# A fused MoE, attention and FP4 network on one core: every product of the PSUM ring as a step of one bank

## The chip, the cores and the metric

The kernel runs on one core of a Trainium2 chip. The metric is the device time of one execution in microseconds; the median of three runs of the kernel before is 1781.5 us (1780.8 to 1783.6). Engines are called as the profile calls them: PE (TensorE), ACT (ScalarE), DVE (VectorE), POOL (GpSimd) and SP.

## What is computed

Eight sequences of 512 tokens with 256 features pass two layers, in float32:

```
x1  = x + L(moe(x))                      # L: linear 256x256 with LoRA and bias
moe = sum over the top 2 of 8 experts + a shared one (two of 128 here)
      expert: (leaky(x Wg) * (x Wu)) Wd, hidden width 128
out = x1 + ffn(attention(x1))
attention: layer norm, 16 query heads, one key/value head of 64 plus a null key,
           l2-normalised q and k, relative bias table, causal softmax, Wout, layer norm
ffn: fp4(x) Wgate, Wup -> silu(gate)*up, width 704 -> fp4 -> Wdown
```

The bias table, all weight folding and quantisation are done once at the start.

## The kernel before

**Data.** Tokens lie in four tiles of 128 (t = 0 to 3). Per sequence PE makes: 8 transposes of x (kind XT), the router (RT), ten experts, each a gate and an up product of 512 columns in three high/low passes (E) and a down product for four token tiles (D); then the head of the attention (NT transposes of the normalised x, KV, KT, Q for each tile, QT transposes of queries), 64 head tiles (S scores, T transposes of the probabilities, PV products with the values), and for each token tile the tail WN, WO (output projection), XQ, GU (gate and up in two halves of 352 columns), HT (six transposes of the hidden values) and DN. A letter r behind a kind (Er, Dr, NTr, XTr, HTr) is the work on ACT or DVE that reads its result; Qc, Qe, Qs and Qr are the steps that copy, square, sum and normalise the queries, SI and SU are the two steps behind GU, LN2 reads WO, XF and HF are quantisation chains on DVE, OE the output of four heads. WT, WD and WM prepare weights once in the first section.

**PSUM.** Scores take two banks, probs_t one and attn_out one. The other four banks are the ring (`ring`, two tensors of two banks). Each ring product takes the next place in a strict rotation. `ONE_BANK` (line 114) lists the kinds with one bank; all others take an aligned pair (`banks_of`, line 539), and skip a bank when the place is odd. `unit` (line 1489) makes PE wait for `ring_freed` of the earlier holders of its banks; the reader increments that semaphore when it is done. So the pair of an expert is given back only after its last reader on DVE, `expert` (line 1792): ACT makes 0.01 times the gate (line 1373), DVE takes the maximum (1798) and multiplies with the up product (1800). `add_expert` (line 1803) adds a down product of four tiles to the tokens and frees its pair.

**Order.** Each engine runs its steps in an order that `schedule` (line 549) plans when the program is built: a list scheduler with a cost for each part of a step (`parts`, line 84: a letter for the engine and a time), a latency between engines (`latency`, line 531), the dependences of `after` (line 155) and a number for each step in `WANTED` that breaks ties between steps that can start at the same time. There are five sections: the first sequence's experts and attention head with the weight preparation; the loop body, in which one sequence's attention runs together with the experts and the head of the next one and the tail of the one before; and the sections that fill and empty this pipeline. `offset` (line 122) says to which neighbour a step belongs. The loop's plan is the same in every pass.

**One transposed tile.** `prob_transposes` (line 1623) writes the single bank probs_t, so each T waits for the copy (Tr, line 1423 on ACT or 1914 on DVE) of the one before. When nothing else is put between two of them, PE waits for the copy.

The line that ties a pair together, and the planner's key:

```
    at = (at + 1) // 2 * 2 % BANKS
    return at, at + 1
...
            key = (start, not urgent, target[s], s)
```

Of the kernel before, what the change touches and what calls it, by code (L numbers as in the profile page):

```python
# [37 lines left out]
P = 128  # L38
# [35 lines left out]
WGRP = 4  # L74
# [9 lines left out]
def parts(kind, i):  # L84
    w = i // H + 1
    return {

        "LX": "D3", "XT": "T.93", "XTr": "A.9 V1.14", "XB": "G2.3", "RT": "T2.6", "RTr": "V3.5 A.2", "RW": "V1.8",
        "E": "T2.8", "Er": "A.6 V1.35", "D": "T1.73", "Dr": "V1.57" if i < NE else "V1.14",

# [3 lines left out]

        "S": f"T{(.5, .56, .78, 1.02)[min(2 * i // H, TT - 1)]}", "M": f"V{.13 + .133 * w}", "X": f"A{.28 + .107 * w}", "T": f"T{.109 * w}",
        "Tr": f"A{.05 + .107 * w}/V{.065 + .133 * w}", "PV": f"T{.43 + .43 * (i * PG // H + 1)}",

        "NL": "V.08 A.1", "DE": "V.42 A.32", "RB": "A.3", "OE": "V.3",

        "WN": "T.11", "WNr": "A.16", "WO": "T3.9", "WOr": "V.82 G.46", "LN2": "V.45",  # L100
        "XF": f"V{F4X_TIMES[i % F4X]}", "XQ": "T.22", "XQr": "A.26", "GU": "T2.37", "SI": "A.5 V.46", "SU": "V.46",
        "HF": f"V{F4H_TIMES[i % F4H]}", "HT": "T.65", "HTr": "A.72", "KEEP": "G.97", "DN": "T2.6", "DNr": "V.34",
        "ST": "D3",


        "WF": f"V{2 * F4H_TIMES[i % F4H]}", "WT": "T.9", "WTr": "A.9", "WD": "T.87", "WDr": "A.9", "WM": "T3.5", "WMr": "A.9",
    }[kind]
# [6 lines left out]
ONE_BANK = {"QT", "WO", "XQ", "DN", "RT", "KT", "WN"}  # L114
# [7 lines left out]
def offset(kind, i):  # L122


    if kind in A_KINDS or kind in HEAD_KINDS and (kind[0] != "Q" or i < (2 if kind in ("QT", "QTr") else 1)):
        return 1
    behind = {"T": SLOTS - 1, "Tr": SLOTS - 1, "PV": GROUPS - 1, "NL": GROUPS - 1, "DE": GROUPS - 1, "RB": GROUPS - 1,
              "OE": GROUPS - 1,
              "XF": F4X * (TT - 1), "HF": F4H * (TT - 1), "GU": 2 * (TT - 1), "SI": 2 * (TT - 1), "SU": 2 * (TT - 1), "KEEP": TT}
# [16 lines left out]
def counts():  # L146
    return {"LX": 1, "XT": 1, "XTr": 1, "XB": 1, "RT": 1, "RTr": 1, "RW": 1, "E": NX, "Er": NX, "D": NX, "Dr": NX,
            "MK": 1, "VC": 1, "LN": 1, "LNX": 1, "NT": 2, "NTr": 2, "KV": 1, "KVr": 1,
            "KN": 1, "KX": 1, "KT": 1, "KTr": 1, "Q": TT, "Qc": TT, "Qe": TT, "Qs": TT, "Qr": TT, "QT": 2 * TT, "QTr": 2 * TT, "S": SLOTS // 2,
            "M": SLOTS, "X": SLOTS, "T": SLOTS, "Tr": SLOTS, "PV": GROUPS, "NL": GROUPS, "DE": GROUPS, "RB": GROUPS,  # L150
            "OE": GROUPS, "WN": TT, "WNr": TT, "WO": TT, "WOr": TT, "LN2": TT, "XF": TT * F4X, "XQ": TT, "XQr": TT, "GU": 2 * TT,
            "SI": 2 * TT, "SU": 2 * TT, "HF": TT * F4H, "HT": TT, "HTr": TT, "KEEP": TT, "DN": TT, "DNr": TT, "ST": TT}


def after(kind, i):
# [7 lines left out]
    if kind in ("E", "Er", "D", "Dr"):  # L163
        k = place(i)
        earlier = lambda kind, by: [(kind, EXPERTS[k - by])] if k >= by else []
        if kind == "E":
            return [("XTr", 0)] + earlier("E", 1) + earlier("D", HIDS)
        if kind == "Er":
            return [("E", i)]
        if kind == "Dr":  # L170
            return [("D", i)] + earlier("Dr", 1)
        return [("Er", i), ("RW", 0), ("XB", 0), ("WMr", k // WGRP)] + earlier("D", 1) + (
            [("KEEP", 2), ("KEEP", 3)] if k == NX - 1 else [])
    return {
        "WF": [("WF", i - 1)] if i else [], "WTr": [("WT", i)],
        "WT": [("WF", (min(i // 2, 2) + 1) * F4H - 1), ("D", EXPERTS[-1])] + ([("WT", i - 1)] if i else []),
        "WD": [("WM", i - 1)] if i else [], "WDr": [("WD", i)], "WM": [("WDr", i)], "WMr": [("WM", i)],
        "LX": [("MK", 0)], "XT": [("LX", 0)], "XTr": [("XT", 0)], "XB": [("XTr", 0)], "RT": [("XTr", 0)],
        "RTr": [("RT", 0)], "RW": [("RTr", 0)],
        "VC": [("PV", GROUPS - 1)], "LN": [("Dr", EXPERTS[-1])],  # L180
        "LNX": [("LN", 0), ("Qs", 3)], "NT": [("LNX", 0), ("Q", 3)], "NTr": [("NT", i)],
        "KV": [("NTr", 0), ("NTr", 1), ("Qr", 3)], "KVr": [("KV", 0), ("VC", 0)], "KN": [("KVr", 0)],
        "KX": [("KN", 0)], "KT": [("KX", 0), ("S", SLOTS // 2 - 2)], "KTr": [("KT", 0), ("S", SLOTS // 2 - 1)],
        "Q": [("NTr", 0), ("NTr", 1), ("KV", 0)] + ([("QT", 2 * i - 1)] if i > 1 else []),
        "Qc": [("Q", i)], "Qe": [("Qc", i)], "Qs": [("Qe", i)], "Qr": [("Qs", i), ("NL", (4 * i - 5) % (4 * TT))],
# [15 lines left out]
        "GU": [("XQr", i // 2)] + ([("GU", i - 1)] if i % 2 else []),  # L201
        "SI": [("GU", i)], "SU": [("SI", i)], "HF": ([("HF", i - 1)] if i % F4H else []) + [("SU", i // F4H * 2), ("SU", i // F4H * 2 + 1)],
        "HT": [("HF", i * F4H + F4H - 1)], "HTr": [("HT", i)], "KEEP": back("ST", i, 2, TT) if i else [],
        "DN": [("HTr", i), ("KEEP", i)], "DNr": [("DN", i)], "ST": [("DNr", i)],
# [3 lines left out]
def ahead(kind, i):  # L208


    if kind in ("E", "Er", "D", "Dr"):
        k = place(i)
        return [(kind, EXPERTS[k - 1])] if k else []
# [1850 lines left out]
```

## Time and profile before

| what | us |
|---|---|
| median of three runs | 1781.5 |
| the profiled execution | 1781.75 |
| its span, first to last instruction | 1779.9 |
| PE busy | 1605.2 |
| DVE busy | 1303.3 |
| ACT busy | 872.9 |
| POOL busy | 178.6 |

The transposes of x (line 1500) start a pass of the loop; their starts at 371.7, 572.7, 773.8, 974.8, 1173.7 and 1374.4 us cut the span into stretches of 198.9 to 201.1 us. Before 87.3 us weights are prepared, up to 189.9 us the first sequence's experts and attention head run, from 1575 us on only the last sequence is left, and from 1726 us its last token tile goes through the tail. Idle time of PE in a stretch is its length less PE's busy time; the view of waits names who ended it. Where a matmul's start follows the start of the one before at the group's usual distance, nothing was lost between them, even where the lengths overlap.

### The profile page before, as it was taken

The numbers are of one execution on the slowest core, as the hardware profiler recorded it, in microseconds if no ns is written. First come the engines' busy times: TensorE is split into PE (matmuls) and PEld (weight loads), VectorE is DVE, ScalarE is ACT, GpSimd is POOL, SyncE is SP. The second block draws the span as 40 slices with busy tenths as digits, with TensorE's granted clock in tenths as the row PEclk, the third lists the DMA queues.
The fourth block names the chain that finished last, engine by engine and source line by source line (L and its number), as shares of the span: only waits on it lengthen the run. The fifth ranks groups of instructions, "written<-read, shape, count | busy, mean of one in ns | idle before, by whom it ended". The sixth has DMA issues, their size and how long they took to land. (4 is left out here: it accounts for less than half of the span.)

```text
span 1779.9 us, 28633 instructions
## 1 busy us (share of the span) xinstructions
PE 1605.2 (90%) x9332; PEld 1136.7 (64%) x9332; DVE 1303.3 (73%) x3778; ACT 872.9 (49%) x2323; POOL 178.6 (10%) x149
## 2 busy tenths in 40 slices
PE   2487899999999999999999999999999999998785
PEld 2275667767766776667766776667766776665553
DVE  3595687877777777767777877777777877777663
ACT  1122445555466445555466445555466445565540
POOL 1000100020001100020001100020001100020000
PEclk9699899999999999999999999999999999999997
DMA  6491000000000000000000000000000000000000
GB/s 177 90 126 54 13 1 4 4 16 4 4 4 16 1 4 4 4 16 4 4 4 16 1 4 4 4 16 4 4 4 15 1 4 4 4 4 4 4 4 6
DMA packets 24407, 29.50 MB, mean 17 GB/s; under 512 B 2814, under 2 KB 19238, under 8 KB 24262
## 3 DMA queue, kind: packets, MB, share of 16 engines
q1 hardware_dynamic: 21632, 23.86, 6.2%
q10 hardware_dynamic: 2054, 2.11, 0.5%
q8 instruction: 77, 1.26, 0.3%
q0 software_dynamic: 576, 1.71, 0.3%
q14 instruction: 68, 0.56, 0.1%
HBM read 18.23 MB, written 9.44 MB: 16 GB/s over the span
## 5 line engine op out<-in xcount | busy, mean ns | idle before, releaser
L1419 ACT ACTIVATE sb_late<-sb_late,sb_minus_max 128x512 f32<-128x512 f32 (+3 forms) x512 | 284.9, 557 | 149.3 <-DVE sb_minus_max L1909 143.4
L1909 DVE CUSTOM_DVE_ANT_0 sb_late<-scores,sb_toeplitz,sb_null_s 128x512 f32<-128x512 f32 (+3 forms) x512 | 270.6, 546 | 92.5 <-PE scores L1621 52.2
L1423 ACT ACTIVATE sb_late<-probs_t 128x512 f32<-128x512 f32 (+3 forms) x445 | 196.0, 440 | 241.7 <-PE probs_t L1631 217.9
L1631 PE MATMUL probs_t<-sb_ident,sb_late 128*128 128x128 f32 x1280 | 233.1, 280 | 35.7 <-ACT sb_late L1423 31.5
L1631 PEld LDWEIGHTS probs_t<-sb_ident,sb_late 128*128 128x128 f32 x1280 | 151.2, 141 | 97.1 <-issue 64.1
L1643 PE MATMUL attn_out<-sb_late,sb_values 128*64 128x256 f32 x1280 | 167.1, 390 | 4.5 <-DVE sb_late L1943 2.8
L1533 PE MATMUL ring<-sb_down_w,sb_hidT 128*128 128x256 f32 x640 | 157.2, 389 | 6.0 <-DVE sb_hidT L1800 5.9
L1533 PEld LDWEIGHTS ring<-sb_down_w,sb_hidT 128*128 128x128 f32 x640 | 117.8, 192 | 29.3 <-DVE sb_hidT L1800 8.4
L1320 POOL TENSOR_TENSOR sb_qss<-sb_qss,sb_minus_half 128x16 f32<-128x16 f32 x32 | 93.0, 2906 | 379.4 <-DVE sb_qss L1878 378.8
L1660 PE MATMUL ring<-sb_wout_w,sb_late 128*128 128x256 f32 x512 | 123.3, 397 | 0.0
L1643 PEld LDWEIGHTS attn_out<-sb_late,sb_values 128*64 128x64 f32 x1280 | 81.5, 136 | 62.2 <-issue 28.2
L1590 PE MATMUL ring<-sb_wq_w,sb_xnT 128*128 128x512 f32 x256 | 118.3, 606 | 1.4 <-DVE sb_q_low L1895 1.4
L1621 PE MATMUL scores<-sb_k_high,sb_q_high 64*128 64x512 f32 (+3 forms) x512 | 110.9, 430 | 0.0
L1660 PEld LDWEIGHTS ring<-sb_wout_w,sb_late 128*128 128x128 f32 x512 | 100.0, 200 | 15.2 <-issue 1.5
L1373 ACT ACTIVATE sb_hidT<-ring 128x512 f32<-128x512 f32 x80 | 47.6, 596 | 117.4 <-PE ring L1522 117.3
L1693 PE MATMUL ring<-sb_fd_w,sb_late 128*128 128x256 f32 x384 | 93.5, 395 | 3.8 <-ACT sb_late L1456 3.5
L1419 ACT ACTIVATION_READ_ACCUMULATOR sb_late<-sb_late,sb_minus_max 128x1 f32 x512 | 96.2, 188 | 0.0
L1820 DVE SCALAR_TENSOR_TENSOR sb_x_tok<-ring,sb_weights,sb_x_tok 128x256 f32<-128x256 f32 x224 | 92.6, 476 | 3.9 <-PE ring L1533 3.9
L1677 PE MATMUL ring<-sb_fg_w,sb_late 128*128 128x352 f32 x256 | 90.4, 476 | 4.3 <-DVE sb_x L1820 3.1
L1439 ACT ACTIVATE sb_rinv<-attn_out 128x256 f32<-128x256 f32 x128 | 48.2, 377 | 84.6 <-PE attn_out L1648 83.9
L1677 PE MATMUL ring<-sb_fu_w,sb_late 128*128 128x352 f32 x256 | 87.1, 463 | 0.0
L1949 DVE BATCH_NORM_STATS2 sb_stats<-ring 128x6 f32<-128x256 f32 x32 | 13.8, 432 | 97.1 <-PE ring L1662 97.1
(243 smaller groups left out, 3053.7 us busy)
## 6 DMA issues: line engine op xcount, KB each, us to landing
bias_rows<-sb_xnT SPq DMA_DIRECT2D x1, 5120.0 KB, 53.8
sb_x_tok<-in_x_dram SPq DMA_DIRECT2D x8, 512.0 KB, 4.0
sb_toeplitz<-bias_rows SPq DMA_DIRECT2D x16, 256.0 KB, 5.2
out_dram<-sb_late SPq DMA_DIRECT2D x32, 128.0 KB, 1.7
sb_down_w<-in_L_cond_w_down_dram POOLq DMA_DIRECT2D x1, 1024.0 KB, 8.5
sb_wq_w<-in_L_cond_Wq_dram ACTq DMA_DIRECT2D x1, 1024.0 KB
sb_wout_w<-in_L_cond_Wout_dram ACTq DMA_DIRECT2D x8, 128.0 KB
sb_stage<-in_L_cond_w_gate_dram SPq DMA_DIRECT2D x2, 512.0 KB, 12.2
```

Of the source, the lines that this page charges most:

```text
L1320: pool.tensor_tensor(qss[:, t % 2, 2, :], qss[:, t % 2, 1, :], minus_half[:, :], ALU.pow).then_inc(q_rn, 1)
L1419: act.activation(prob[:, n % 3, 0:width], prob[:, n % 3, 0:width], ACT.Exp, scale=-1.0, bias=minus_max[:, n:n + 1], accum_out=row_sum[:, n ...
L1423: copy_probs(act, q, n, lambda out, in_: act.activation(out, in_, ACT.Copy))
L1533: mm = pe.matmul(w[:, t * D:(t + 1) * D], hidT[:, place(e) % HIDS, t * P:(t + 1) * P], down_w[:, e, :], start=True, stop=True)
L1590: mm = pe.matmul(w[:, half * 512:(half + 1) * 512], xnT[:, c, t * P:(t + 1) * P], wq_w[:, c, half * 512:(half + 1) * 512], start=(c == 0), ...
L1621: mm = pe.matmul(scores[r][:, 0:width], a[rows, :], b[rows, 0:width], start=(n == 0), stop=(n == len(products) - 1), tile_position=(r * DH ...
L1631: mm = pe.transpose(probs_t[:, j * P:(j + 1) * P], prob[:, n % 3, j * P:(j + 1) * P], ident[:, :])
L1643: mm = pe.matmul(attn_out[r * DH:(r + 1) * DH, 0:2 * P], values[:, j, :], probT[:, (2 * i + r) % PAIRS, j, :, :].rearrange("p h t -> p (h ...
L1660: pe.matmul(w[:, 0:D], oT[:, j, :], wout_w[:, j, :], start=(j == 0), stop=False)
L1677: mm = pe.matmul(w[:, k * 512:k * 512 + HH], xqT[:, c, :], fw[:, c, half * HH:(half + 1) * HH], start=(c == 0), stop=(c == DC - 1))
L1693: mm = pe.matmul(w[:, 0:D], hT[:, k, :], fd_w[:, k, :], start=(k == 0), stop=(k == HK - 1))
L1909: dve.tensor_tensor_reduce(prob[:, n % 3, 0:width], scores[n % 2][:, 0:width], toeplitz[:, h, SEQ - width:SEQ], -1.0, null_s[:, t % 2, 1, ...
```

## The change

All ring kinds take one bank. Products that took a pair are cut into two steps: E becomes gate (even index) and up (odd), D becomes the token tiles 0, 1 and 2, 3, XT and NT are cut by feature half, KV by two token tiles, Q into halves of 512 columns, GU into gate and up of each half, HT into four and two transposes, WT into eleven steps, WD and WM into five of two experts. Each step has its own wait for a bank and its own increment of `ring_filled`, and its reader is cut with it where one instruction read both banks (XTr, Dr of the shared experts, KVr, Qc, HTr). The matmuls of the products stay the same; four transposes that filled up the last WD unit go. The planner's key becomes the later of the possible start and the wanted time, 20 ns are added to each part on PE and DVE, some costs are set anew, and `WANTED` holds a new set of numbers.

```diff
-WGRP = 4
+WGRP = 2
-ONE_BANK = {"QT", "WO", "XQ", "DN", "RT", "KT", "WN"}
...
 def banks_of(kind, at):
-    if kind in ONE_BANK:
-        return (at,)
-    at = (at + 1) // 2 * 2 % BANKS
-    return at, at + 1
+    return (at,)
...
-    queue = {s: [[(a[0], round(1000 * float(a[1:]))) for a in p.split("/")] for p in q] for s, q in queue.items()}
+    queue = {s: [[(a[0], round(1000 * float(a[1:])) + 20 * (a[0] in "TV")) for a in p.split("/")] for p in q] for s, q in queue.items()}
...
-            key = (start, not urgent, target[s], s)
+            key = (max(start, target[s]), not urgent, target[s], s)
...
-        "E": "T2.8", "Er": "A.6 V1.35", "D": "T1.73", "Dr": "V1.57" if i < NE else "V1.14",
+        "E": "T1.43", "Er": "V.68" if i % 2 else "A.6 V.68", "D": "T.87", "Dr": "V.79" if i // 2 < NE else "V.6",
...
-        "DN": [("HTr", i), ("KEEP", i)], "DNr": [("DN", i)], "ST": [("DNr", i)],
+        "DN": [("HTr", 2 * i), ("HTr", 2 * i + 1), ("KEEP", i)], "DNr": [("DN", i)], "ST": [("DNr", i)],
```

The kernel's steps, by two examples (PE, then DVE); the others are cut in the same way:

```diff
-            def expert(sec, q, e):
-                w = unit(sec, "E", e)
-                read(pe, sec, "XT", 0)
-                for i, (high, low) in enumerate(((gate_high, gate_low), (up_high, up_low))):
-                    steps = [(a, b, c) for a, b in ((high, x_high), (high, x_low), (low, x_high)) for c in range(DC)]
-                    for n, (a, b, c) in enumerate(steps):
-                        mm = pe.matmul(w[:, i * SEQ:(i + 1) * SEQ], a[:, c, e, :].bitcast(F32R),
-                                       b[:, c, :].bitcast(F32R), start=(n == 0), stop=(n == len(steps) - 1))
+            def expert(sec, q, i):
+                w = unit(sec, "E", i)
+                for c in range(DC):
+                    read(pe, sec, "XT", c)
+                e = i // 2
+                high, low = (up_high, up_low) if i % 2 else (gate_high, gate_low)
+                steps = [(a, b, c) for a, b in ((high, x_high), (high, x_low), (low, x_high)) for c in range(DC)]
+                for n, (a, b, c) in enumerate(steps):
+                    mm = pe.matmul(w[:, :], a[:, c, e, :].bitcast(F32R), b[:, c, :].bitcast(F32R), start=(n == 0),
+                                   stop=(n == len(steps) - 1))
                 mm.then_inc(ring_filled, 1)
...
-                dve.wait_ge(leak_ready, done(q * NX, k))
-                dve.tensor_tensor(hidden, w[:, 0:SEQ], hidden, ALU.max).then_inc(leaky_ready, 1)
-                dve.wait_ge(leaky_ready, done(q * NX, k))
-                dve.tensor_tensor(hidden, w[:, SEQ:2 * SEQ], hidden, ALU.mult)\
-                   .then_inc(ring_freed[sec.bank("E", e)], 1)
+                if i % 2 == 0:
+                    dve.wait_ge(leak_ready, done(q * NX, k))
+                else:
+                    read(dve, sec, "E", i - 1)
+                dve.tensor_tensor(hidden, w[:, :], hidden, ALU.mult if i % 2 else ALU.max)\
+                   .then_inc(ring_freed[sec.bank("E", i)], 1)
```

## Rows read from the trace of the kernel before

**Rows 1.** The page: busy us of each engine, share of the span, instructions.

```profile
PE 1605.2 (90%) x9332; PEld 1136.7 (64%) x9332; DVE 1303.3 (73%) x3778; ACT 872.9 (49%) x2323; POOL 178.6 (10%) x149
```

**Rows 2.** Busy time of each engine by stretch: start:end, length, then PE, PEld, DVE, ACT, POOL, granted clock, DMA share, GB/s.

```profile
87.30:189.90 102.60, 82.09 (x361) 61.27 (x359) 70.49 (x129) 25.01 (x44) 9.91 (x7) 0.90 0.50 85
189.90:371.70 181.80, 176.16 (x1075) 125.56 (x1073) 142.98 (x433) 101.37 (x280) 19.50 (x13) 1.00 0.02 6
...
572.70:773.80 201.10, 193.19 (x1144) 137.45 (x1145) 153.79 (x459) 107.53 (x291) 21.17 (x16) 0.99 0.02 6
...
1575.00:1726.00 151.00, 129.84 (x820) 85.44 (x818) 106.36 (x340) 83.65 (x244) 12.46 (x11) 0.99 0.01 4
```

**Rows 3.** Waits of PE in one pass of the loop, 572.7 to 773.8 us: total, times, longest.

```profile
PE probs_t L1631 <- ACT sb_late L1423: 3.1, 5, 0.8
PE ring L1654 <- DVE sb_late L1943: 1.4, 1, 1.4
PE ring L1575 <- ACT sb_xnT L1381: 0.9, 1, 0.9
PE ring L1500 <- DMA sb_x_tok<-in_x_dram: 0.8, 1, 0.8
PE ring L1668 <- DVE sb_late L740: 0.7, 2, 0.5
PE ring L1677 <- DVE sb_x L1820: 0.5, 1, 0.5
```

**Rows 4.** Timeline of PE: start, length, instructions, idle time before.

```profile
604.54 1.45 PE L1677 MATMUL ring<-sb_fg_w,sb_late 128*128 128x352 f32 x4
605.83 1.35 PE L1677 MATMUL ring<-sb_fu_w,sb_late 128*128 128x352 f32 x4
...
612.60 1.89 PE L1533 MATMUL ring<-sb_down_w,sb_hidT 128*128 128x256 f32 x8
614.33 0.27 PE L1631 MATMUL probs_t<-sb_ident,sb_late 128*128 128x128 f32 x1
614.35 0.70 PE L1522 MATMUL ring<-sb_x_high,sb_gate_high 128*128 128x512 f32 x2
...
617.20 0.27 PE L1631 MATMUL probs_t<-sb_ident,sb_late 128*128 128x128 f32 x1
...
657.74 1.35 PE L1677 MATMUL ring<-sb_fg_w,sb_late 128*128 128x352 f32 x4
658.93 1.35 PE L1677 MATMUL ring<-sb_fu_w,sb_late 128*128 128x352 f32 x4
...
708.39 0.52 PE L1631 MATMUL probs_t<-sb_ident,sb_late 128*128 128x128 f32 x3 [0.67 <-ACT sb_late L1423]
```

**Rows 5.** Waits of PE from 87.3 to 189.9 us.

```profile
PE ring L1599 <- DVE sb_qn L1887: 8.3, 1, 8.3
PE ring L1533 <- DVE sb_hidT L1800: 5.5, 5, 2.8
...
PE ring L1522 <- DVE sb_hidT L1800: 0.7, 2, 0.5
```

**Rows 6.** Waits of PE from 1575 us to the end.

```profile
PE probs_t L1631 <- ACT sb_late L1423: 11.3, 18, 1.0
```

**Rows 7.** Groups by shape over the whole span: busy us, mean ns | idle before.

```profile
L1798 DVE TENSOR_TENSOR sb_hidT<-ring,sb_hidT 128x512 f32<-128x512 f32 x80 | 55.0, 688 | 10.8 <-ACT sb_hidT L1373 10.7
...
L1373 ACT ACTIVATE sb_hidT<-ring 128x512 f32<-128x512 f32 x80 | 47.6, 596 | 117.4 <-PE ring L1522 117.3
...
L1409 ACT ACTIVATE sb_qn<-ring 128x1024 f32<-128x1024 f32 x32 | 32.9, 1027 | 50.1 <-PE ring L1590 50.1
...
L1815 DVE TENSOR_TENSOR sb_x_tok<-ring,sb_x_tok 128x1024 f32<-128x1024 f32 x16 | 19.5, 1218 | 0.2
```

**Rows 8.** Timeline of PE: the output projection in two places of one pass.

```profile
580.99 5.31 PE L1660 MATMUL ring<-sb_wout_w,sb_late 128*128 128x256 f32 x16
...
632.75 3.62 PE L1660 MATMUL ring<-sb_wout_w,sb_late 128*128 128x256 f32 x16
```

More of the change, by code:

```diff
@@ L163, in after @@
     if kind in ("E", "Er", "D", "Dr"):
-        k = place(i)
-        earlier = lambda kind, by: [(kind, EXPERTS[k - by])] if k >= by else []
+        k, half = place(i // 2), i % 2
+        earlier = lambda kind, by, half=1: [(kind, 2 * EXPERTS[k - by] + half)] if k >= by else []
         if kind == "E":
-            return [("XTr", 0)] + earlier("E", 1) + earlier("D", HIDS)
+            return [("XTr", 0), ("XTr", 1)] + ([("E", i - 1)] if half else earlier("E", 1) + earlier("D", HIDS))
         if kind == "Er":
-            return [("E", i)]
+            return [("E", i)] + ([("Er", i - 1)] if half else [])
@@ new lines @@
+        "KTr": (47053,),
+        "KV": (-67871, -32393,),
+        "KVr": (32799, 13517,),
+        "KX": (5179,),
+        "LN": (59756,),
+        "LNX": (-262484,),
+        "LX": (-208082,),
+        "NT": (-153880, 23028,),
+        "NTr": (-78027, -78903,),
+        "Q": (76150, 4419,),
+        "QT": (-312731, -171178,),
+        "QTr": (-182719, -71113,),
+        "Qc": (-249049, -22801,),
+        "Qe": (21654,),
+        "Qr": (106470,),
+        "Qs": (-308127,),
+        "RT": (-40392,),
@@ L612, in plans @@
     steps = [(kind, i) for kind, n in counts().items() for i in range(n)]
-    once = [("WF", i) for i in range(3 * F4H)] + [(kind, i) for kind in ("WT", "WTr") for i in range(6)]
+    once = [("WF", i) for i in range(3 * F4H)] + [(kind, i) for kind in ("WT", "WTr") for i in range(11)]
     once += [(kind, i) for kind in ("WD", "WDr", "WM", "WMr") for i in range(-(-NX // WGRP))]
@@ L1505, in router @@
                 w = unit(sec, "RT", i)
-                read(pe, sec, "XT", 0)
+                for c in range(DC):
+                    read(pe, sec, "XT", c)
                 for t in range(TT):
@@ L1584, in key_transposes, with queries @@
                 mm.then_inc(ring_filled, 1)
-            def queries(sec, q, t):
-                w = unit(sec, "Q", t)
-                for half in range(2):
-                    for c in range(DC):
-                        mm = pe.matmul(w[:, half * 512:(half + 1) * 512], xnT[:, c, t * P:(t + 1) * P],
-                                       wq_w[:, c, half * 512:(half + 1) * 512], start=(c == 0), stop=(c == DC - 1))
+            def queries(sec, q, i):
+                w = unit(sec, "Q", i)
+                t, half = i // 2, i % 2
+                for c in range(DC):
+                    mm = pe.matmul(w[:, :], xnT[:, c, t * P:(t + 1) * P], wq_w[:, c, half * 512:(half + 1) * 512],
+                                   start=(c == 0), stop=(c == DC - 1))
                 mm.then_inc(ring_filled, 1)
@@ L1690, in ffn1_down @@
                 w = unit(sec, "DN", t)
-                read(pe, sec, "HT", t)
+                for i in (2 * t, 2 * t + 1):
+                    read(pe, sec, "HT", i)
                 for k in range(HK):
@@ L1809, in add_expert @@
                 else:
[L1810 removed]
+                    read(dve, sec, "D", 2 * EXPERTS[k - 1] + half)
                 total = x_tok if k < NX - 1 else x1
@@ L1833, in ln_stats @@
                 link = Chain(dve, ln_step, q * LN_LINKS, LN_LINKS)
-                read(dve, sec, "D", EXPERTS[-1])
+                for half in range(2):
+                    read(dve, sec, "D", 2 * EXPERTS[-1] + half)
                 for t in range(TT):
@@ L1852, in key_norms @@
                 link = Chain(dve, k_step, q * K_LINKS, K_LINKS)
-                read(dve, sec, "KV", i)
+                for half in range(2):
+                    read(dve, sec, "KV", half)
                 keys = kv[:, :, 0:DH]
```

529 lines of the change are left out of this document (254 added, 275 removed), and 347 rows, old and new, of tables (WANTED, w).

## The prediction

> **What bounds the kernel now.** I read the page's busy times first: PE is busy for 1605.2 of 1779.9 us, DVE for 1303.3, ACT for 872.9 [rows 1]. The change leaves all matmuls but four as they are, so it can win only PE's idle time, or lose by making more. Second, the same by stretch [rows 2]. One pass of the loop, 572.7 to 773.8 us, lasts 201.1 us and has 201.1 - 193.2 = 7.9 us of idle PE. There are six such passes (371.7 to 1575 us). The stretch of the first sequence (87.3 to 189.9) has 20.5 us idle, the next 5.6, and the last sequence's attention (1575 to 1726) 21.2. DVE is busy for 153.8 us of a pass and ACT for 107.5, so neither is the bound on average. Third, who ends PE's waits in a pass [rows 3]: 3.1 us in five waits for the copy of transposed probabilities; 1.4 at WN for the attention output; 0.9 at KV for the copies behind NT; 0.8 at XT for the load of x; 0.7 at XQ for the quantisation chain; 0.5 at GU for DVE's line 1820. Only that last one is a wait for a bank of the ring. The waits for copies are places where the plan had nothing to put between two T steps: at 708.39 a T begins after 0.67 us of waiting [rows 4]. What stands ready otherwise is long: from 614.35 to 617.20 an E takes 2.85 us [rows 4].
>
> **What the cuts cost PE.** Per sequence the ring goes from 66 to 104 steps (E +10, D +10, GU +8, Q +4, HT +4, XT +1, KV +1), that is 38 more; eight sequences make 304, WT, WD and WM add 9 more, 313. Does a step boundary cost PE time? Two groups of equal matmuls, 16 long 3.62 us [rows 8] and 8 long 1.89 us [rows 4], give (3.62 - 1.89) / 8 = 0.216 us per matmul. The D of 8 at 612.60 is followed by the T at 614.33, 1.73 us = 8 x 0.216 later: its increment and the T's waits cost nothing. The other bound: the gate of a GU at 604.54 is followed by its up product after 1.29 us, the one at 657.74 after 1.19 [rows 4], so a start can cost 0.10 us without any wait being shown. I take 0, as most boundaries in the timeline fit it, and keep 0 to 0.10 us, 0 to 31 us in all, for the range.
>
> The Trainium skill (TensorE: Matmul & The Clock Gate, The cost: per-tile semaphore tail) gives about 26 ns of tail for each increment of a semaphore by a matmul, and speaks against the change: by that figure, an estimate, 313 increments cost 8.2 us. The D boundary above does not show it.
>
> **What the cuts cost ACT and DVE.** An ACT copy of 1024 columns takes 1.027 us, one of 512 0.596 [rows 7]: each cut costs 0.17 us. Qc is cut 4 times, HTr 4, XTr and KVr once: 1.7 us per sequence. NTr goes from four short copies to two, which gives some back. DVE: 1.218 us against 2 x 0.688 [rows 7], 0.16 for each of two Dr and one XTr, 0.5 us. ACT is idle for 93 us of a pass and DVE for 47 [rows 2]; that covers them, and I take 0. If the cover is gone, that is where a copy stands before a T, PE pays the 0.17 us each.
>
> **The first sequence, 87.3 to 189.9 us.** D waits five times for the multiplication on DVE (line 1800), 5.5 us in all, 2.8 the longest [rows 5]. Before, ACT's copy of the gate (0.60) and DVE's maximum (0.69) can start only when the up product is done too, since a pair is announced once. Cut, they run while PE makes the up product (2.85 / 2 = 1.43 us), and only the multiplication follows it. Each wait shrinks by up to 0.60 + 0.69 = 1.29 us: four go and 2.8 becomes 1.5, so -4.0 us. Two E starts that waited 0.7 us for the release of a pair [rows 5] lose that. The 8.3 us wait for the first queries [rows 5] is a chain of Q, Qc, Qe, Qs, Qr; half of Qc now runs beside the second half of Q, -0.4. NTr with two copies instead of four saves ACT up to 2 x 0.17 us ahead of KV; I take -0.2. The four transposes left out are under 0.27 us each, the length of the single one at 614.33 [rows 4], and overlap; I take 0.1 each, -0.4. Sum -5.7 us. What is late next there is the quantisation of the weights, which DVE does between these steps.
>
> **A pass of the loop.** The wait at GU (0.5) goes: it waited for all four tiles of a D; now the earlier half gives its bank back two of DVE's four multiplications sooner. KV gains 0.2 as above. The 3.1 us at T: PE needs about 0.7 us of work for each of five gaps. With 38 more pieces, of 0.9 to 1.7 us instead of 1.7 to 3.6, the planner can place one in more of them. No row says how many; bounds are none and all (0 and 3.1 us); I take the middle, 1.5, since work of the ring is ready at most times, and the waits are where it was all put in lumps elsewhere. WN, XT and XQ keep their 2.9 us: they wait for work whose length the change leaves. So -2.2 us a pass, six passes -13.2. The stretch 189.9 to 371.7 has the same mix with 5.6 us of idle time: -1.0.
>
> **The last sequence.** Between 1575 us and the end T waits 18 times for ACT's copy, 11.3 us [rows 6], with only the tail's own steps as filler. GU and HT in pieces fill, as I judge, four of them at 11.3 / 18 = 0.63 us: -2.5. The last tile's tail is a serial chain; cutting HT lets its copy begin two transposes sooner, -0.2 at 0.1 each as above.
>
> **Clock.** The output projection at 580.99 took 5.31 us, the same 16 matmuls at 632.75 3.62 [rows 8]: 1.7 us for a few microseconds at 1.2 instead of 2.4 GHz, after short products and waits. Whether the new order has such a place is open; I take no change and keep 1.7 us a pass either way.
>
> **The sum** against the profiled execution's own 1781.75 us (its span plus 1.85 around it): -5.7 - 13.2 - 1.0 - 2.5 - 0.2 = -22.6, so 1759.2. That execution stands 0.25 us above the median of the runs, so against the median it is **1759 us**.
>
> **Rivals.**
>
> *Only the ring's own waits go,* so that the cuts do less than they seem to. The new order fills no more T gaps than the old one. Then a pass gains the 0.5 of GU alone, 3 us for six, with the 5.7 of the first sequence: 1773. For it: just one of the six waits in [rows 3] is a ring wait, and the order is found by a search whose result no row shows. Against: the gaps lie where lumps are long. Chance 0.20.
>
> *The gain is cancelled.* Waits move from T to others: new waits of 2 to 3 us a pass at HT, XQ or S. About 1781. Chance 0.12.
>
> *Slower: starts just after a release.* Every one of the 38 added steps waits for its own bank in the strict rotation of four. When a bank comes free only as PE arrives, its start costs the 0.10 us that the GU at 604.54 shows; for all 38 that is 3.8 us a sequence, 31 us in all, more than the gains: 1759 + 31 = 1790. It decides once more than about 22 of 38 starts are of that kind (22 x 0.10 = 2.2 us, what a pass gains), or half as many if a visible wait of 0.1 us comes with them. For it: steps that held two banks for 2.85 us now hold one for 1.43, so PE comes to each bank sooner than its reader on a loaded DVE may be through. Against: the same columns are in flight as before, and no bank is skipped. Chance 0.21.
>
> *The increments cost.* A pause at every finished product, which would be a loss spread over all boundaries without a wait. The D boundary bounds it by 0.01 us, 3 us over 313: 1762. By the page's tail it would be 1767, an estimate. Chance 0.03.
>
> **The numbers.** The forecast has the remaining 0.44. A measurement of this kernel tells about 0.2% (3.6 us) from no change. Faster: 0.44 + 0.20 + 0.03 = 0.67; same 0.12; slower 0.21. The range begins where all T gaps, half of WN and the clock's drop go, 1759 - 6 x 2.9 = 1742, and ends a little past the slower rival's price, 1791; the forecast alone would have 1742 to 1773.
>
> **What would show it.** In the changed kernel's windows a pass should last about 199 us with PE busy for 193; in its waits GU should no longer wait for line 1820's successor, T should wait two or three times; in the first sequence no D should wait over 1.5 us. If starts cost, PE's busy time grows and the distance from an E half to the next group exceeds 1.38 to 1.43 us. If the plan's waits moved, the list of waits has new names at the same idle sum. I am wrong if a pass has more than 8 us of idle PE, or if PE's busy time rises by more than 1 us a pass.

## The result and the profile after

The changed kernel takes 1730.5 us, the median of four runs (1727.3 to 1732.1), against 1782.0 for the kernel before on the same chip: the ratio is 0.9704 (95% interval 0.9691 to 0.9718), 51.5 us less. I had forecast 1759 and a range of 1742 to 1791. The direction is right, the gain is more than twice the forecast, and the result lies below the range.

One thing in my own text has to be put right first. The change also raises the planner's handover times (the time that the plan puts between the end of a part on one engine and its use on another): into PE from 160 to 260 ns, between the other engines from 60 to 130; only from PE to PE it falls, from 200 to 0. Neither my account of the change nor my prediction weighed this; I named only the 20 ns and the key. The lines are these (the second one says which reader gives back a bank of the cut GU):

```diff
 def latency(a, b):
-    return 200 if a == "T" else 160 if b == "T" else 60
+    return 0 if a == b == "T" else 200 if a == "T" else 260 if b == "T" else 130
...
+    if kind == "GU":
+        return "SU" if i % 2 else "SI", i // 2
```

The page of the changed kernel, its span and the busy times, answers to [rows 1]. Idle PE is 1728.6 - 1593.1 = 135.5 us, before 1779.9 - 1605.2 = 174.7: 39.2 us less idle and 12.1 us less busy.

```profile
span 1728.6 us, 29311 instructions
...
PE 1593.1 (92%) x9328; PEld 1140.2 (66%) x9328; DVE 1301.3 (75%) x3768; ACT 867.0 (50%) x2428; POOL 178.6 (10%) x149
```

Cut where the transposes of x begin (now at 83.7, 176.8, 362.2, ... 1339.8 us), the two kernels compare so:

| stretch, us | before | after | difference |
|---|---|---|---|
| to the first transposes of x | 87.3 | 83.7 | -3.6 |
| first sequence | 102.7 | 93.1 | -9.6 |
| second stretch | 181.7 | 185.4 | +3.6 |
| mean of the five passes that begin and end with transposes of x | 200.5 | 195.5 | -5.0 each, -25.0 |
| the rest (the last pass of the loop and the last sequence) | 405.6 | 388.8 | -16.8 |

The windows of the changed kernel, columns as in [rows 2]:

```profile
83.70:176.80 93.10, 81.73 (x371) 63.65 (x369) 73.07 (x140) 26.51 (x56) 9.54 (x5) 0.89 0.58 97
176.80:362.20 185.40, 181.58 (x1100) 128.99 (x1098) 144.84 (x441) 104.04 (x297) 20.70 (x16) 0.98 0.02 6
362.20:556.10 193.90, 189.60 (x1147) 136.49 (x1145) 153.47 (x456) 106.41 (x302) 21.06 (x17) 1.00 0.02 7
556.10:752.70 196.60, 192.53 (x1147) 138.50 (x1145) 153.86 (x456) 106.17 (x302) 21.07 (x17) 0.98 0.02 6
```

And one pass of the kernel before that [rows 2] does not have, the fourth, which ran at full clock throughout:

```profile
974.80:1173.70 198.90, 191.52 (x1144) 136.25 (x1145) 153.46 (x456) 106.84 (x288) 21.16 (x16) 1.00 0.02 6
```

Passes at a granted clock of 1.00 are the fair pair: 198.9 us with 191.5 busy and 7.4 idle before, 193.9 with 189.6 busy and 4.3 idle after. So 3.1 us of the 5.0 are idle time and 1.9 busy time. The clock gave none of the gain: the changed kernel's mean granted clock is 0.967, that of the kernel before 0.972. Who ends PE's waits in a pass after (556.1 to 752.7 us) answers to [rows 3]:

```profile
PE probs_t L1654 <- ACT sb_late L1442: 2.6, 4, 1.2
PE scores L1644 <- DVE sb_minus_max L1939: 1.2, 1, 1.2
PE attn_out L1666 <- ACT sb_late L1442: 0.2, 1, 0.2
```

The reader is to see what is missing: the waits at WN (1.4), KV (0.9), XT (0.8), XQ (0.7) and GU (0.5) of [rows 3] are all gone, 4.3 us. The wait between T steps, the one that I thought the pieces would fill, shrank from 3.1 to 2.6 only (2.8 in the first of the fair pair), and one new wait of 1.2 us came in at S.

Waits of PE in the first sequence (83.7 to 176.8 us) answer to [rows 5]. D (now line 1560) does not wait at all; the 8.3 us for the first queries (now line 1622) are 3.6, but another wait of 3.6 us stands ahead of them now, at NT (line 1588) for the layer norm. PE's idle time there falls from 20.5 to 11.4 us.

```profile
PE ring L1622 <- DVE sb_qn L1917: 3.6, 1, 3.6
PE ring L1588 <- DVE sb_qn L1875: 3.6, 1, 3.6
PE ring L1613 <- DVE sb_q_low L1925: 1.5, 1, 1.5
PE ring L1598 <- ACT sb_xnT L1401: 0.9, 1, 0.9
PE ring L1547 <- DVE sb_hidT L1824: 0.8, 1, 0.8
```

Waits of PE from 1535 us on answer to [rows 6]: T waits 13 times, 7.4 us, where it waited 18 times, 11.3 us. HT (line 1708) waits longer than before, 15.5 us where the same wait took 11.3.

```profile
PE ring L1708 <- DVE sb_late L761: 15.5, 3, 8.6
PE probs_t L1654 <- ACT sb_late L1442: 7.4, 13, 0.9
PE ring L1691 <- DVE sb_late L761: 6.2, 1, 6.2
```

What a boundary costs is in PE's timeline, columns as in [rows 4]:

```profile
605.37 0.62 PE L1547 MATMUL ring<-sb_x_high,sb_gate_high 128*128 128x512 f32 x2
605.83 0.62 PE L1547 MATMUL ring<-sb_x_low,sb_gate_high 128*128 128x512 f32 x2
606.29 0.62 PE L1547 MATMUL ring<-sb_x_high,sb_gate_low 128*128 128x512 f32 x2
606.74 0.38 PE L1654 MATMUL probs_t<-sb_ident,sb_late 128*128 128x128 f32 x2
...
608.55 1.03 PE L1560 MATMUL ring<-sb_down_w,sb_hidT 128*128 128x256 f32 x4
609.42 2.75 PE L1716 MATMUL ring<-sb_fd_w,sb_late 128*128 128x256 f32 x12
...
635.53 1.45 PE L1700 MATMUL ring<-sb_fg_w,sb_late 128*128 128x352 f32 x4
636.82 1.35 PE L1700 MATMUL ring<-sb_fu_w,sb_late 128*128 128x352 f32 x4
638.00 0.38 PE L1654 MATMUL probs_t<-sb_ident,sb_late 128*128 128x128 f32 x2
```

Half of an E takes 606.74 - 605.37 = 1.37 us, half of a D 0.87 = 4 x 0.217: the increment and the next bank's wait add nothing. The gate of a GU is followed by its up product after 1.29 us, as before the cut [rows 4]; the up product, which now begins a step of its own and takes its own bank, is followed after 1.18. The new start shows none of the 0.10 us, so this is no price of every ring start.

### The profile page after: what moved, and what is told of

It reads as the page before. It is cut to its first block, busy times and chain, and to the rows that moved or that the text cites. A ratio compares the mean times of both kernels' runs of the same rounds, so it can differ in the third digit from the quotient of the medians.

```text
span 1728.6 us, 29311 instructions
## 1 busy us (share of the span) xinstructions
PE 1593.1 (92%) x9328; PEld 1140.2 (66%) x9328; DVE 1301.3 (75%) x3768; ACT 867.0 (50%) x2428; POOL 178.6 (10%) x149
## 4 chain that ended last, share of the span: by engine, by line
PE 83%; DVE 5%; issue 4%; ACT 3%; POOL 0%; DVEq 0%; POOLq 0%; ACTq 0%
PE ring L1547 13%; PE scores L1644 9%; PE ring L1700 9%; PE attn_out L1666 9%; PE probs_t L1654 8%; PE ring L1560 8%; PE ring L1613 7%; PE ring L1683 6%; PE ring L1716 5%; PE attn_out L1671 3%; PE ring L1622 2%; PE ring L1708 1%; ACT sb_late L1442 1%; PE ring L1598 1%; DVE sb_late L1939 1%
## 5 line engine op out<-in xcount | busy, mean ns | idle before, releaser
L1442 ACT ACTIVATE sb_late<-probs_t 128x256 f32<-128x256 f32 (+3 forms) x479 | 209.4, 437 | 251.4 <-PE probs_t L1654 232.5
L1654 PE MATMUL probs_t<-sb_ident,sb_late 128*128 128x128 f32 x1280 | 235.3, 282 | 28.1 <-ACT sb_late L1442 26.9
L1654 PEld LDWEIGHTS probs_t<-sb_ident,sb_late 128*128 128x128 f32 x1280 | 154.9, 142 | 108.0 <-issue 76.6
L1613 PE MATMUL ring<-sb_wq_w,sb_xnT 128*128 128x512 f32 x256 | 124.1, 610 | 1.5 <-DVE sb_q_low L1925 1.5
L1683 PE MATMUL ring<-sb_wout_w,sb_late 128*128 128x256 f32 x512 | 116.3, 380 | 0.0
L1824 DVE TENSOR_TENSOR sb_hidT<-ring,sb_hidT 128x512 f32<-128x512 f32 x160 | 107.9, 681 | 3.5 <-PE ring L1547 2.2
L1683 PEld LDWEIGHTS ring<-sb_wout_w,sb_late 128*128 128x128 f32 x512 | 96.0, 190 | 12.6
L1847 DVE SCALAR_TENSOR_TENSOR sb_x_tok<-ring,sb_weights,sb_x_tok 128x256 f32<-128x256 f32 x224 | 95.4, 476 | 4.8 <-PE ring L1560 4.6
L1644 PE MATMUL scores<-sb_mask_row,sb_mask_one 64*128 64x512 bf16 (+3 forms) x512 | 80.1, 310 | 7.5 <-DVE sb_minus_max L1939 7.4
## 6 DMA issues: line engine op xcount, KB each, us to landing
sb_stage<-in_L_cond_w_gate_dram SPq DMA_DIRECT2D x2, 512.0 KB, 11.4
```

The lines of the kernel that those rows point to most:

```text
L1442: copy_probs(act, q, n, lambda out, in_: act.activation(out, in_, ACT.Copy))
L1613: mm = pe.matmul(w[:, :], xnT[:, c, t * P:(t + 1) * P], wq_w[:, c, half * 512:(half + 1) * 512], start=(c == 0), stop=(c == DC - 1))
L1644: mm = pe.matmul(scores[r][:, 0:width], a[rows, :], b[rows, 0:width], start=(n == 0), stop=(n == len(products) - 1), tile_position=(r * DH ...
L1654: mm = pe.transpose(probs_t[:, j * P:(j + 1) * P], prob[:, n % 3, j * P:(j + 1) * P], ident[:, :])
L1683: pe.matmul(w[:, 0:D], oT[:, j, :], wout_w[:, j, :], start=(j == 0), stop=False)
```

## The experiments

All ratios are to the kernel before on the same chip. Two theories stood at the start. **Cuts:** the pieces themselves win time, as they are announced and released earlier. **Order:** the new order wins it, which the cuts and the planner's new times allow. The slower rival and the price of increments were tested beside them.

**Does a boundary cost?** The first kernel has 1568 more increments of an unused semaphore by matmuls (such a line stands in E, as shown, and in D, Q, WO, GU and DN). The second puts three waits that are already met ahead of each ring step, some 2500 waits, 312 in a pass; in the page they show as 1217 more instructions, 30528 for 29311.

```diff
+                    if n < len(steps) - 1:
+                        mm.then_inc(pe_aside, 1)
```

```diff
+                for _ in range(3):
+                    pe.wait_ge(main_set, 3)
                 return view(sec, *step)
```

> The changed kernel (1730.5 us) with an increment of an unused semaphore on a further 196 matmuls of each sequence (E, D, Q, GU, DN and WO), 1568 in all, five times the 313 that the change adds. Theory: an increment costs PE nothing that others see, as the D boundary of the kernel before showed: 1730 +- 3 us. Rival, the tail of about 26 ns for each increment: 1568 x 0.026 = 41 us, 1771.

> The changed kernel with three further waits, each on a semaphore that has long been reached, ahead of each of the 104 ring steps of a sequence: some 2,500 waits. Theory: a met wait costs PE nothing since its queue runs ahead of the matmuls: 1730 +- 3 us. Rival, a start costs time for each wait it passes (0.10 us was the upper bound taken for a step): at 0.03 us a wait 75 us, 1805.

Measured: 1730.1 us (0.9702, 0.9684 to 0.9720) and 1726.2 (0.9679, 0.9662 to 0.9695), the changed kernel 1730.5. The passes of the first are those of the changed kernel to 0.1 us (193.9, 196.6, 196.4, 193.9 and 196.8 us for 193.9, 196.6, 196.4, 193.9 and 196.9), so increments cost nothing here. The second's passes at a granted clock of 1.00 take 194.1, 194.1 and 194.4 us: 312 met waits cost 0.2 to 0.5 us a pass, if anything. Its total is 4 us lower as the clock falls less, in two of its five passes and not in three (mean granted clock 0.972 for 0.967); that is no gain of the waits. The rival of the increments falls with this. The slower rival spoke of banks that come free just as PE arrives, which a met wait doesn't test; it falls by the result itself: PE's busy time in a pass went down by 1.9 us and not up by 3.8.

**Does the earlier announcement, or the earlier release, win it?** In the third kernel ACT waits, for each gate of an expert whose up product stands next to it in the plan, for that one too, as it had to before. In the fourth PE takes the bank of a first half of D, GU or Q only when the second half's reader is done too; the expert is left as it is.

```diff
+                if next_to(sec, i):
+                    filled(sec, "E", i + 1)
                 act.activation(hidT[:, k % HIDS, :], w[:, :], ACT.Copy, scale=0.01).then_inc(leak_ready, 1)
```

```diff
+                if who[k] and who[k][0] in ('D', 'GU', 'Q') and who[k][1] % 2 == 0:
+                    other = who[k][0], who[k][1] + 1
+                    if other in self.holds:
+                        (bank, *_), count = self.holds[other]
+                        needed[bank] = max(count, needed.get(bank, 0))
```

> The changed kernel, but where the up product of an expert follows its gate directly on PE (7 of 10 in the first section, 4 of 10 in the loop), ACT waits for both, as it did with a pair. Theory that early announcement is what removed the D waits of the first sequence: D waits come back there, up to 7 x 1.3 us less slack, some 3 to 6 us, and little in the loop: 1735. Rival, that the order alone removed them: 1730 to 1732.

> The changed kernel with its order, but whoever takes the bank of the first half of a D, a GU or a Q waits until both halves have been read, as with a pair. Theory that the earlier release of halves is a small part of the gain in a pass: new ring waits of 0.5 to 1.5 us a pass, 1734 to 1741. Rival, that the order never needs the earlier release: 1730 to 1732. Second rival, that the whole gain hangs on it: above 1760.

The third takes 1729.7 us (0.9692, 0.9676 to 0.9708), as the changed kernel does, and its first sequence 93.6 us against 93.1, with one wait of D of 0.2 us. So the early start of ACT's copy beside the up product, on which my whole 4.0 us for D rested, is not what removed D's waits. What is left is the order: the first D starts at 102.71 us, 10.3 us after the first gate at 92.36, and other work stands between pieces that used to be one step, as PE's timeline of the changed kernel shows for the first expert. The timeline shows this order; that nothing else about the cuts helps D is inferred. In the loop the equal totals hide a small price. All five passes of the third kernel run at a clock of 1.00 and take 194.4 to 194.8 us, where those of the changed kernel at that clock take 193.9. So announcing early is worth 0.5 to 0.9 us a pass, and the third kernel gets it back as its clock falls in none of the five passes.

```profile
92.36 0.70 PE L1547 MATMUL ring<-sb_x_high,sb_gate_high 128*128 128x512 f32 x2
92.90 0.63 PE L1547 MATMUL ring<-sb_x_low,sb_gate_high 128*128 128x512 f32 x2
93.37 0.62 PE L1547 MATMUL ring<-sb_x_high,sb_gate_low 128*128 128x512 f32 x2
93.83 1.89 PE L1579 MATMUL ring<-sb_kv,sb_x 128*128 128x256 f32 x8
95.36 0.81 PE L1547 MATMUL ring<-sb_x_high,sb_up_high 128*128 128x512 f32 x2
```

The fourth takes 1742.7 us (0.9770, 0.9750 to 0.9789), 12.2 more, and more than I had expected. Its first sequence takes 96.3 us (93.1), its passes at a clock of 1.00 take 195.7 to 195.9 (193.9). Its waits over the span have a new name, the expert's start (line 1554, which is 1547 in the changed kernel) behind the reader of D (1854, was 1847), and T waits 27.7 us where the changed kernel has 26.9:

```profile
PE probs_t L1661 <- ACT sb_late L1449: 27.7, 47, 1.5
...
PE scores L1651 <- DVE sb_minus_max L1946: 7.4, 7, 1.2
...
PE ring L1554 <- DVE sb_x_tok L1854: 3.7, 7, 1.8
```

So the earlier release is used: the order counts on it. It is not an amount that the cuts win in any order, since the order was not searched again with the late release.

**Cuts or planner?** The order follows from the numbers in `WANTED`, so exchanging a part of the change alone makes no sense without new numbers. I searched them anew for each combination, from nothing, by the same annealing on the planner's own end time of PE, twice for most. The edits are the planner's three lines (the handovers, the 20 ns, the key), in the kernel before or taken back in the changed one. The costs that the change sets anew were not exchanged: they stay with the kernel, pairs or cut.

```diff
-    return 200 if a == "T" else 160 if b == "T" else 60
+    return 0 if a == b == "T" else 200 if a == "T" else 260 if b == "T" else 130
...
-    queue = {s: [[(a[0], round(1000 * float(a[1:]))) for a in p.split("/")] for p in q] for s, q in queue.items()}
+    queue = {s: [[(a[0], round(1000 * float(a[1:])) + 20 * (a[0] in "TV")) for a in p.split("/")] for p in q] for s, q in queue.items()}
...
-            key = (start, not urgent, target[s], s)
+            key = (max(start, target[s]), not urgent, target[s], s)
```

> The kernel before, products in pairs as they were, with the changed planner (longer latencies, 20 ns on each part of PE and DVE, the new key) and numbers in WANTED searched anew by annealing from zero for this kernel. Theory P, that the planning did the loop and the cuts did the first sequence: a pass of 195 to 196 us, in all 1740 to 1750. Theory C, that the cuts gave the planner its room: a pass of 199 to 201 us, in all 1765 to 1785.

> The changed kernel with all products cut, but the planner of before (old latencies, no 20 ns, old key), its numbers searched anew for this kernel in the same way. Theory P: the order is again too tight for the real handovers, a pass of about 200 us, in all 1765 to 1780 with the first sequence's 10 us kept. Theory C: 1730 to 1745.

> Control: the kernel before with its own planner, only WANTED searched anew in the same way (planned loop 192.1 us against the 189.8 of the numbers it had). It tells what another search alone does: 1780 to 1800 in both theories. If it comes out near 1740, the old numbers were simply bad and neither theory holds.

> Control: the changed kernel with only WANTED searched anew in the same way (planned loop 193.1 us against 195.2, the fourth section 164.8 against 157.0). Both theories: 1725 to 1740; its distance from 1730 is the spread that a search brings.

> The kernel before in pairs, planned with the longer latencies and 20 ns, but with the old key; numbers searched from zero. Theory, that true handovers keep the plan and the chip together: the pass comes out within 4 us of the planned 201.4, where plans with the old latencies were 8.7 to 12.7 us above theirs. Rival, that it is the new key: a pass 9 us or more above its plan, over 208 us, in all above 1820.

> The changed kernel, cut, with the longer latencies and 20 ns, but the old key; numbers searched from zero, planned loop 196.3 us. Same theory: a pass of 197 to 201 us and a first sequence of 89 to 93 us, in all 1750 to 1775. Rival, the key: a pass over 205 us.

> As x5, pairs with the whole changed planner, from another start of the search (planned loop 197.9 us against 193.0). It gives the spread of a search: a pass of 198 to 202 us, the first sequence 100 +- 2 us again.

> As x8, the changed kernel with WANTED from another start of the search (planned loop 195.0 us). A pass of 196 to 201 us, the first sequence 89 to 93 us. If cuts help a pass by themselves, x8 and x12 lie together below x5 and x11 by more than those differ from each other.

> Pairs with the planner of before, second start of the search (planned loop 191.6 us). If old latencies make plans that the chip can't keep, a pass is 8 to 13 us above its plan: 200 to 205 us, in all 1790 to 1825. If x7 was an unlucky search, under 1785.

> Cut products with the planner of before, another start (planned loop 188.0 us, the lowest of all). The plan promises 7 us a pass less than the changed kernel's 195.2. With the old latencies it should come out 9 to 14 us above its plan, 197 to 202 us, in all 1755 to 1785 and the first sequence 89 to 94 us. If the planner did nothing for cut products, it would be at 190 us a pass and below 1700 in all.

In the table, "plan" is the planner's end of PE for the loop's section and "pass" the mean of five passes, as above.

| products, planner, numbers | us | ratio (95%) | first seq. | plan | pass |
|---|---|---|---|---|---|
| pairs, old, given (kernel before) | 1782.0 | 1 | 102.7 | 189.8 | 200.5 |
| pairs, old, searched (x7) | 1817.7 | 1.0204 (1.0179 to 1.0229) | 103.1 | 192.1 | 204.8 |
| pairs, old, searched (x13) | 1812.1 | 1.0171 (1.0152 to 1.0191) | 100.0 | 191.6 | 202.4 |
| pairs, new times, old key (x9) | 1810.0 | 1.0153 (1.0133 to 1.0172) | 96.9 | 201.4 | 203.7 |
| pairs, new (x5) | 1765.2 | 0.9907 (0.9891 to 0.9924) | 100.3 | 193.0 | 196.9 |
| pairs, new (x11) | 1797.9 | 1.0080 (1.0059 to 1.0100) | 95.4 | 197.9 | 201.6 |
| cut, old (x6) | 1781.8 | 1.0001 (0.9988 to 1.0014) | 92.5 | 192.6 | 201.3 |
| cut, old (x14) | 1763.2 | 0.9892 (0.9870 to 0.9914) | 92.1 | 188.0 | 198.1 |
| cut, new times, old key (x10) | 1765.6 | 0.9903 (0.9882 to 0.9925) | 91.5 | 196.3 | 198.2 |
| cut, new (x8) | 1764.5 | 0.9886 (0.9854 to 0.9917) | 88.9 | 193.1 | 199.4 |
| cut, new (x12) | 1765.9 | 0.9899 (0.9879 to 0.9919) | 96.8 | 195.0 | 197.4 |
| cut, new, given (changed kernel) | 1730.5 | 0.9704 (0.9691 to 0.9718) | 93.1 | 195.2 | 195.5 |

Against what was expected: x7 and x8, the controls, missed by 18 and 25 us, so a search of mine costs more than I had thought. x5's pass of 196.9 us fits neither theory, x6's total lies just above the range of theory P. x9, x10, x13 and x14 came out inside their ranges; x11 and x12 did in the pass but not in the first sequence (95.4 us for 98 to 102, 96.8 for 89 to 93). The sign that was set down with x12 for cuts that help a pass by themselves did not appear: the passes of x8 and x12 (199.4 and 197.4) lie between those of x5 and x11 (196.9 and 201.6).

What follows, and how surely. (1) With numbers found in the same way the whole change is worth the mean of x8 and x12, 1765.2, less that of x7 and x13, 1814.9: -49.7 us, close to the measured -51.5. With two searches on each side, 5.6 and 1.4 us apart, the change as a whole is no luck of its numbers. (2) The given numbers of both kernels are better than mine, by about 33 us before and 35 after; how they were found I don't know. (3) The parts: the cuts under the old planner give 1814.9 to 1772.5, -42; the new planner on top -7. The other way round, the planner with pairs gives 1814.9 to 1781.5, -33, and the cuts -16. With the new times and the old key the cuts give -44 (x9, x10). But two searches of one combination differ by up to 33 us (x5, x11), as much as the effect. That the cuts help is likely: the five searched orders with cuts take 1768.2 us on the mean, the five with pairs 1800.6, and of those five only x5 comes down to the others. How much of the change is the planner's stays open. (4) The key shows no effect for the cut kernel (x10, one search, against x8 and x12: 1765.6 against 1764.5 and 1765.9). For pairs it is unclear. (5) The first sequence is shorter with the cuts on the mean of five, 92.4 against 99.1, though the two groups overlap (96.8 and 95.4).

The plan's column must be read with care. With the old times a pass on the chip takes 8.7 to 12.7 us more than the plan (before, x6, x7, x13, x14), with the new ones 0.3 to 6.3 (all others of the table). One would put that down to the handovers, but the planner's own numbers say otherwise. For the kernel before, the plan of the loop holds 182.8 us of work and 7.0 us of idle time on PE, where the chip has 191.5 busy and 7.4 idle in the pass at full clock; for the changed kernel it holds 189.2 and 6.0, where the chip has 189.6 and 4.3. So the old plan falls short almost wholly in PE's work, which it counts too low. The 20 ns on each of the 216 steps of PE (4.3 us) and the costs set anew make up most of that, and not the handovers. Nor is a shorter plan a shorter pass: x8's is 193.1 and its pass 199.4, the changed kernel's 195.2 and 195.5.

One handover is too short in the old plan, as three T steps in a row in the kernel before show, PE and then ACT in the timeline:

```profile
714.16 0.52 PE L1631 MATMUL probs_t<-sb_ident,sb_late 128*128 128x128 f32 x3 [0.67 <-ACT sb_late L1423]
715.35 0.52 PE L1631 MATMUL probs_t<-sb_ident,sb_late 128*128 128x128 f32 x3 [0.67 <-ACT sb_late L1423]
```

```profile
714.72 0.49 ACT L1423 ACTIVATE sb_late<-probs_t 128x384 f32<-128x384 f32 x1 [0.70 <-PE probs_t L1631]
```

From T to T it is 1.19 us. The old plan has 0.327 + 0.20 + 0.371 + 0.16 = 1.06 us for it, the changed kernel's 0.37 + 0.20 + 0.371 + 0.26 = 1.20. That is 0.13 us for each such gap. What the longer handovers do by themselves was not run: x9 and x10 have them together with the 20 ns.

**Two versions that go on from the change.** Searched orders showed a wait that the changed kernel does not have: x8's XT waits for the load of x (400 to 1340 us; line 1415 there is XT).

```profile
PE ring L1415 <- DMA sb_x_tok<-in_x_dram: 12.3, 4, 4.1
```

The plan allows the load 3 us; in the changed kernel it takes 3.9 in the median (512 KB), to which its issue and handover come. So one kernel takes the changed one with only the first section's numbers from x8 (88.9 us there); the other plans the load at 5 us, has the first three sections searched again and keeps the last two.

```diff
-        "LX": "D3", "XT": "T.46", "XTr": "A.55 V.63", "XB": "G2.3", "RT": "T1.85", "RTr": "V3.5 A.2", "RW": "V1.8",
+        "LX": "D5", "XT": "T.46", "XTr": "A.55 V.63", "XB": "G2.3", "RT": "T1.85", "RTr": "V3.5 A.2", "RW": "V1.8",
```

> The changed kernel with only its first section's numbers exchanged for those of x8, whose first sequence took 88.9 us against 93.1. If sections add up, 4 to 5 us less than the changed kernel: 1726. If the next section gives it back, 1730.

> The changed kernel with the load of x planned at 5 us instead of 3, since x8 waited up to 4.1 us for it, and the first three sections searched anew (planned loop 191.2 us). If that wait was what x8 lacked, a pass of 193 to 195 us and 1710 to 1728 in all; if the spread of searches has other causes, 196 to 200 us a pass and 1735 to 1760.

Measured: 1724.1 us (0.9673, 0.9657 to 0.9690) and 1719.1 (0.9638, 0.9622 to 0.9654). The first one's first sequence takes 89.1 us, so sections add up. The second is the fastest of all, 11.4 us or 0.7% below the changed kernel. Its pass takes 194.4 us on the mean, but 194.0 to 194.4 at a clock of 1.00, no less than the 193.9 of the changed kernel: in the loop it gains as the clock falls in one pass of five and not in three, and outside it the second stretch takes 180.0 us for 185.4. So the longer load took away x8's wait, but it has not been shown that it is what won the 11.4 us. No wait for the load is left in 400 to 1340 us; what is left is mostly one wait of T of 3 us a pass, this time for the exponential (line 1330):

```profile
PE probs_t L1546 <- ACT sb_late L1330: 14.7, 5, 3.0
PE probs_t L1546 <- ACT sb_late L1334: 3.7, 6, 0.7
PE scores L1536 <- DVE sb_minus_max L1831: 2.5, 4, 0.6
```

## Why the prediction was right or wrong

The forecast was -22.6 us, the result -51.5. Of the 28.9 us between them the five passes make 14, the last pass and the last sequence 12, the first sequence 4, the part ahead of it 4, and the second stretch takes 5 back.

- **What bounds it:** right. PE's idle time fell and DVE and ACT stayed under it. That only PE's idle time could be won was not: 12.1 us of the gain are busy time, 1.9 a pass. I had put this term at nothing because the matmuls are the same. Which instructions give it was not isolated. The rows show one way in which a wait can hide in busy time: the single T at 614.33 has a length of 0.27 us, yet the next matmul starts 0.02 us after it [rows 4], so a wait shorter than such an overlap is not counted as idle.
- **Boundaries cost nothing:** right, and firmly for the increments (1568 of them, passes equal to 0.1 us). The 0 to 31 us that I kept for the range, and the whole slower rival with its 0.21, rested on one GU start of 0.10 us. It is there before and after the cut, at the gate, and the start that the cut adds does not have it.
- **The increments' tail:** the Trainium skill (TensorE: Matmul & The Clock Gate, The cost: per-tile semaphore tail) has about 26 ns for each, for small tiles that run side by side in the array and each increment. Carried over to the 1568 here, an estimate by that page, it would have been 41 us; the measured time did not move. Matmuls of this kernel follow one another and are not packed so; for them no run here shows the tail.
- **First sequence:** forecast -5.7, measured -9.6, with a further -3.6 ahead of it. That no D waits over 1.5 us held, but for another reason: announcing late again changed nothing, so the 4.0 us were right by luck. The wait for the first queries fell by 4.7, forecast 0.4, and a new one of 3.6 came in at NT.
- **A pass:** this is the step that failed. I forecast -2.2 us, measured is -5.0. The sentence "WN, XT and XQ keep their 2.9 us: they wait for work whose length the change leaves" took a wait to be set by the length of the work that ends it. It is set by where the order puts the two, and the order was new. All three went. The old plan itself says that they were no fixed costs: it has no idle time of PE ahead of WN and XT and 0.15 us ahead of XQ, so it took the inputs to be ready, while T's gaps (3.6 us), KV's 0.9 and GU's 1.0 stand in it. The T gaps, from which I took 1.5, gave 0.5, and T waits four or five times where I had written two or three. That GU no longer waits and that KV gains was right; KV lost its whole 0.9. In idle time a pass gave 3.1 us instead of 2.2, the busy time is the 1.9 that I had at nothing.
- **The handovers:** I overlooked that the planner's latencies rise. By the means of the runs the new planner as a whole is worth 7 to 33 us, with a spread as large as that; what the handovers have of it is open.
- **The last pass and sequence:** forecast -2.2 - 2.5 - 0.2 = -4.9, measured -16.8. I counted T's waits only, four of 18 (five went, 3.9 us). The last sequence (from 1575 us before, from 1535 after) went from 204.9 to 193.6 us, 7.5 of it idle and 3.8 busy time.
- **The second stretch:** forecast -1.0, measured +3.6. PE's busy time there rose from 176.2 us [rows 2] to 181.6, with 25 more matmuls (1075 to 1100) and a clock of 0.98 for 1.00: some of it is work that the order now does here and not later, and some the clock. How much of each was not separated.
- **The range** began at 1742, "all T gaps, half of WN and the clock's drop". These terms add up to 1.6 + 0.7 + 1.7 = 4.0 us a pass and not to the 2.9 that I took; with them it would have begun at 1735, still above the result. Every term was a wait of the old order taken one by one. Nothing stood in it for an order that is better everywhere.

## What to carry to other kernels

When a change replaces a planned order, the waits in the old trace are not fixed costs; ask for each whether the plan has it too. Here the plan had T's, KV's and GU's and did not have WN's and XT's. Compare the plan with the chip in two parts, work and idle time: of the 10.7 us between 189.8 and 200.5 a pass most was work that the plan counted too low (182.8 against 191.5). A better fit of plan and chip is not yet a faster kernel. When numbers that a search found are part of a change, judge it by several searches on each side, as two of them can differ by 2%. And when an experiment gives the same total, compare the passes at one clock before calling it free: the late announcement cost 0.5 to 0.9 us a pass behind an equal total.

## What was not expected of the hardware

Matmul increments are free for the time of this kernel, and waits that are already met nearly so (1568 and some 2500 of them, 1730.1 and 1726.2 us against 1730.5). The granted clock falls after the same events in one pass and not in another. In the changed kernel two waits of 1.20 and 1.16 us stand in a row at 683.6 and 686.2 us, and the clock falls from 2.4 to 1.2 GHz for a time: its mean is 0.88 and then 0.69 in the stretches of 4 us here, and 1.00 again in the one after:

```profile
680.00:684.00 4.00, 3.49 (x28) 2.30 (x28) 3.82 (x9) 2.34 (x7) 0.00 (x0) 1.00 0.01 4
684.00:688.00 4.00, 2.01 (x14) 1.35 (x14) 3.90 (x15) 3.18 (x11) 0.00 (x0) 0.88 0.00 0
688.00:692.00 4.00, 4.00 (x25) 2.42 (x25) 3.27 (x8) 2.89 (x9) 0.00 (x0) 0.69 0.00 0
692.00:696.00 4.00, 4.00 (x29) 3.26 (x29) 2.62 (x10) 3.27 (x11) 0.00 (x0) 1.00 0.00 0
```

Two passes on, at the same place of the same order, the same two waits leave it at 1.00:

```profile
1073.00:1077.00 4.00, 2.80 (x25) 1.90 (x26) 3.82 (x12) 2.71 (x8) 0.00 (x0) 1.00 0.00 0
1077.00:1081.00 4.00, 2.59 (x21) 1.68 (x23) 3.86 (x11) 3.20 (x9) 0.00 (x0) 1.00 0.00 0
```

It also falls where PE has not waited at all. In the same slow pass, from 561.3 to 563.2 us, PE makes the router's matmuls of 16 columns one right behind the other, and the clock falls behind them; in the pass that begins at 949.1 us the same place stays at 1.00. One group of those matmuls, then the windows:

```profile
562.28 0.37 PE L1533 MATMUL ring<-sb_router_w,sb_x_high 128*128 128x16 f32 x2
```

```profile
560.00:564.00 4.00, 4.00 (x34) 3.62 (x32) 3.82 (x5) 0.28 (x1) 3.24 (x1) 1.00 0.00 0
564.00:568.00 4.00, 4.00 (x13) 3.17 (x12) 2.99 (x21) 0.72 (x2) 0.56 (x1) 0.57 0.00 0
957.00:961.00 4.00, 4.00 (x18) 3.28 (x19) 3.00 (x22) 0.83 (x2) 0.56 (x1) 1.00 0.01 2
```

The passes in which the clock falls last 196.4 to 196.9 us, those without 193.9: 2.5 to 3.0 us each. The order of steps is the same in all of them, so it alone doesn't decide this.

Open stay the planner's exact share and the handovers' in it, which matmuls gave the busy time, why the given numbers are better than those searched here, and whether an earlier release alone would help with pairs, which was not tried.
